# Six banks for the groups of the last batch, and another order of ScalarE's exponentials and copies

### Which function is being tuned?

```python
ctx_img, ctx_txt = context[:, :IMG_LEN], context[:, IMG_LEN:]
q = rms_norm(linear(x, q_w, q_b), norm_q_w).reshape(B, L, NH, HD)
k = rms_norm(linear(ctx_txt, k_w, k_b), norm_k_w).reshape(B, -1, NH, HD)
v = linear(ctx_txt, v_w, v_b).reshape(B, -1, NH, HD)
# k_img, v_img: the same from ctx_img with weights of their own
out = (attention(q, k, v) + attention(q, k_img, v_img)).reshape(B, L, DIM)
return linear(out, o_w, o_b)
```

### What does the change do?

For every batch, the first four groups are taken half by half: tiles 0 and 1 with `r` = 0, then both with `r` = 1. VectorE overwrites value tiles 0 and 1 only after four groups are weighed. ScalarE takes the first text exponential between the third and the fourth key projection of the image unit, and copies group 0 and handles the first key projection of the next batch ahead of the eighth exponential.

For the last batch, groups go over six PSUM banks and six buffers, in the order `LAST_ORDER`. VectorE copies groups 0 to 5 and then the odd ones, ScalarE the even ones from 6. A group is weighed four or five turns after it was turned.

```diff
--- before.py
+++ after.py
@@ -110,7 +110,23 @@
 
     u = max(u for u in range(UNITS) if FIRST_GROUP[u] <= n)
     i = n - FIRST_GROUP[u]
+    if n < 4:
+        return n % 2, n // 2
     return FIRST_TILE[u] + i // 2, i % 2
+
+
+LAST_ORDER = ([(t, r) for r in range(2) for t in range(6)] + [(t, r) for t in range(6, VT) for r in range(2)])
+LAST_SLOTS = 6
+
+
+def last_engine(n):
+
+    return "v" if n < 6 or n % 2 else "a"
+
+
+def last_count(n):
+
+    return sum(last_engine(i) == last_engine(n) for i in range(n + 1))
 
 
 def bank_of(parity, u, i):
@@ -165,6 +181,8 @@
         slices = [spare[:, i, :].rearrange("p (f d) -> p f d", f=NF) for i in range(2)]
         pt = [sb(f"b_pt{i}", [P, 4, P]) for i in range(3)]
         rs_b = x[:, 0:C * L]
+        last_pt = pt + [raw[:, i * D:(i + 1) * D].rearrange("p (k n) -> p k n", k=4) for i in range(2)] + [
+            sq[:].rearrange("p a n -> p (a n)")[:, 0:D].rearrange("p (k n) -> p k n", k=4)]
         ident = sb("b_ident", [P, P])
         ones = sb("b_ones", [P, 1])
         kb = sb("b_kb", [P, 2, C])
@@ -181,6 +199,7 @@
         s_ps = [ps(f"b_s{i}") for i in range(4)]
         t_ps, o_ps = ps("b_t"), ps("b_o")
         n_ps, rs_ps = s_ps[3], s_ps[2]
+        last_ps = [t_ps, kv_ps[0], kv_ps[1], s_ps[0], s_ps[1], s_ps[3]]
         x_ps, q_ps, rq_ps, lv_ps, had_ps = s_ps[1], s_ps[0], s_ps[1], s_ps[0], s_ps[0:2]
 
         const_in, ctx_in, o_out = sem("b_const_in"), sem("b_ctx_in"), sem("b_o_out")
@@ -476,6 +495,14 @@
                     wait_from(act, pv_mm, NG * b + n - 2)
                     nc.scalar.copy(to[0:m], t_ps[0:m, :].rearrange("p (k n) -> p k n", k=4)).then_inc(pta_done, 1)
 
+                def last_copy(n):
+                    m = tile_shape(LAST_ORDER[n][0])[0]
+                    act.wait_ge(pt_mm, NG * (B - 1) + n + 1)
+                    if n >= LAST_SLOTS:
+                        act.wait_ge(pv_mm, NG * (B - 1) + n - LAST_SLOTS + 1)
+                    nc.scalar.copy(last_pt[n % LAST_SLOTS][0:m], last_ps[n % LAST_SLOTS][0:m, :].rearrange("p (k n) -> p k n", k=4)
+                                   ).then_inc(pta_done, 1)
+
                 def spread(b):
                     act.wait_ge(rs_mm, b + 1)
                     wait_from(act, oT_done, b)
@@ -500,7 +527,8 @@
                     for u in range(UNITS):
                         n0 = FIRST_GROUP[u]
                         for oc in range(C):
-                            keys(b, bb, u, oc)
+                            if u or oc or first:
+                                keys(b, bb, u, oc)
                             if oc == 1:
                                 if u + 1 < UNITS:
                                     high(b, u + 1, (UNITS * bb + u + 1) % 2)
@@ -508,7 +536,10 @@
                                     high(b + 1, 0, (UNITS * bb + u + 1) % 2)
                             if u and not first and oc % 2 and n0 + oc + 1 < NG:
                                 copy(b - 1, n0 + oc + 1)
-                            if u == 0 and not first and oc % 2 == 0:
+                            if u == UNITS - 1 and oc == 2:
+                                negate(b, 0)
+                                exp(b, 0, 0)
+                            if u == 0 and not first and oc == 2:
                                 copy(b - 1, oc)
                             if u == 0 and first and oc == 1:
                                 turned_x(0)
@@ -527,10 +558,12 @@
                             turned_x(b // 2 + 1)
                         if not first and GROUPS_OF[u] == 6:
                             copy(b - 1, n0 + 6)
-                    negate(b, 0)
-                    for p in range(NP):
+                    for p in range(1, NP):
                         if p == 4 and not first:
                             spread(b - 1)
+                        if p == NP - 1 and not last:
+                            copy(b, 0)
+                            keys(b + 1, 1 - bb, 0, 0)
                         exp(b, 0, p)
 
                 nc.scalar.dma_start(staged[:, 0, :], io["k_w"]).then_inc(w_in[0], 16)
@@ -546,13 +579,12 @@
                 high_w(1)
                 for b in range(B):
                     step(b, b % 2, last=b == B - 1)
-                copy(B - 1, 0)
-                copy(B - 1, 2)
                 negate(B - 1, 1)
                 for p in range(NP):
                     exp(B - 1, 1, p)
-                for n in range(4, NG, 2):
-                    copy(B - 1, n)
+                for n in range(NG):
+                    if last_engine(n) == "a":
+                        last_copy(n)
                 spread(B - 1)
 
             @block.vector
@@ -562,7 +594,7 @@
                     vt = FIRST_TILE[u] + t
                     dve.wait_ge(v_mm, VT * b + vt + 1)
                     if b:
-                        dve.wait_ge(pv_mm, NG * (b - 1) + FIRST_GROUP[u] + 2 * (t + 1))
+                        dve.wait_ge(pv_mm, NG * (b - 1) + (4 if vt < 2 else FIRST_GROUP[u] + 2 * (t + 1)))
                     dve.tensor_copy(V[0:m, vt, :], kv_ps[bank_of(bb, u, C + t)][0:m, :]).then_inc(v_done, 1)
 
                 def copy(b, n):
@@ -571,6 +603,18 @@
                     dve.wait_ge(pt_mm, NG * b + n + 1)
                     wait_from(dve, pv_mm, NG * b + n - 2)
                     dve.tensor_copy(to[0:m], t_ps[0:m, :].rearrange("p (k n) -> p k n", k=4)).then_inc(ptv_done, 1)
+
+                def last_copy(n):
+                    m = tile_shape(LAST_ORDER[n][0])[0]
+                    dve.wait_ge(pt_mm, NG * (B - 1) + n + 1)
+                    if n == 3:
+                        dve.wait_ge(lo_done, UNITS * B)
+                    if n == 5:
+                        dve.wait_ge(ssum_done, 3 * UNITS * B)
+                    if n >= LAST_SLOTS:
+                        dve.wait_ge(pv_mm, NG * (B - 1) + n - LAST_SLOTS + 1)
+                    dve.tensor_copy(last_pt[n % LAST_SLOTS][0:m], last_ps[n % LAST_SLOTS][0:m, :].rearrange("p (k n) -> p k n", k=4)
+                                    ).then_inc(ptv_done, 1)
 
                 def shares(b):
                     dve.wait_ge(eimg_done, NP * (b + 1))
@@ -742,11 +786,12 @@
                     step(b, b % 2)
                 for p in range(NP):
                     scores(B - 1, UNITS - 1, p)
-                copy(B - 1, 1)
-                copy(B - 1, 3)
+                for n in range(6):
+                    last_copy(n)
                 shares(B - 1)
-                for n in range(5, NG, 2):
-                    copy(B - 1, n)
+                for n in range(6, NG):
+                    if last_engine(n) == "v":
+                        last_copy(n)
                 outputs(B - 1)
 
             @block.tensor
@@ -946,6 +991,48 @@
                             last = pe.matmul(o_ps[HD * i:HD * i + HD, (2 * r + jj) * L:(2 * r + jj + 1) * L],
                                              V[0:real, t, head * HD:(head + 1) * HD],
                                              pt[(NG * b + n) % 3][0:real, i, jj * L:(jj + 1) * L],
+                                             start=n == 0 and jj == 0, stop=t == VT - 1,
+                                             skip_group_check=True)
+                    last.then_inc(pv_mm, 1)
+
+                def last_copied(n):
+
+                    done = pta_done if last_engine(n) == "a" else ptv_done
+                    pe.wait_ge(done, NG // 2 * (B - 1) + last_count(n))
+
+                def last_turn(n):
+                    t, r = LAST_ORDER[n]
+                    m, _, col = tile_shape(t)
+                    if n >= LAST_SLOTS:
+                        last_copied(n - LAST_SLOTS)
+                    elif n == 0:
+                        copied(pe, B - 2, NG - 1)
+                    elif n == 1:
+                        pe.wait_ge(v_done, VT * B)
+                    elif n == 3:
+                        pe.wait_ge(s_done, NP * UNITS * B)
+                    if t < SHARED:
+                        pe.wait_ge(etxt_done, NP * (B - 1) + 4 * r + 4)
+                    elif (t, r) == (SHARED, 0):
+                        pe.wait_ge(pimg_done, B)
+                    for i in range(4):
+                        last = pe.transpose(last_ps[n % LAST_SLOTS][0:m, i * P:(i + 1) * P], S[:, 4 * r + i, col:col + m], ident[:])
+                    last.then_inc(pt_mm, 1)
+
+                def last_weigh(n):
+                    t, r = LAST_ORDER[n]
+                    real = tile_shape(t)[1]
+                    last_copied(n)
+                    if n == 0:
+                        wait_from(pe, oT_done, B - 1)
+                    if t == SHARED:
+                        pe.wait_ge(shared_in, 16 * B)
+                    for jj in range(2):
+                        for i in range(4):
+                            head = 8 * r + 4 * jj + i
+                            last = pe.matmul(o_ps[HD * i:HD * i + HD, (2 * r + jj) * L:(2 * r + jj + 1) * L],
```

(12 more changed lines are left out.)

### Where does the old version spend its time?

How to read it: one execution, slowest core, us unless ns; L and a number is a source line. 1 busy time by engine, 2 the same in 40 slices (tenths; PEclk the granted TensorE clock), 3 DMA queues, 4 the chain that set the end, 5 groups by cost and what they waited for, 6 DMA issues and landing times. The chain is left out here.

```text
span 2319.8 us, 51013 instructions
## 1 busy us (share of the span) xinstructions
PE 2185.1 (94%) x21341; PEld 1798.0 (78%) x21344; DVE 863.0 (37%) x2300; ACT 948.1 (41%) x1719; POOL 783.2 (34%) x603
## 2 busy tenths in 40 slices
PE   7999999999999999999999999999998567689999
PEld 6788888888888888888887888888886335477887
DVE  4333333333433333333333333333333367534121
ACT  3444443535253535262635344444534133344140
POOL 4433443333234333442433334334432004033140
PEclk9999999999999999999999999999998778699999
DMA  4111102111110111111111111111110400024120
GB/s 155 38 37 57 42 31 64 39 33 48 47 52 20 48 60 39 34 46 48 48 33 44 55 35 40 37 57 42 36 37 4 165 9 2 22 92 136 46 91 19
DMA packets 70997, 115.39 MB, mean 50 GB/s; under 512 B 47184, under 2 KB 48848, under 8 KB 68464
## 3 DMA queue, kind: packets, MB, share of 16 engines
q1 hardware_dynamic: 67216, 105.79, 14.3%
q10 hardware_dynamic: 3552, 6.34, 0.8%
HBM read 103.69 MB, written 8.42 MB: 48 GB/s over the span
## 5 line engine op out<-in xcount | busy, mean ns | idle before, releaser
L439 ACT ACTIVATE b_kT<-b_kv,b_kb 128x366 f32<-128x366 f32 (+2 forms) x320 | 169.4, 529 | 696.6 <-PE b_kv L775 665.6
L773 PE MATMUL b_kv<-b_hi,w_hi 128*128 128x366 f32 (+2 forms) x1280 | 430.2, 336 | 15.0 <-DVE w_lo L632 15.0
L774 PE MATMUL b_kv<-b_lo,w_hi 128*128 128x366 f32 (+2 forms) x1280 | 400.8, 313 | 0.0
L775 PE MATMUL b_kv<-b_hi,w_lo 128*128 128x366 f32 (+2 forms) x1280 | 398.8, 312 | 0.0
L566 DVE COPY b_V<-b_kv 122x512 f32<-122x512 f32 (+2 forms) x208 | 143.8, 691 | 572.2 <-PE b_kv L797 444.9
L795 PE MATMUL b_kv<-w_hi,b_hi 128*122 128x512 f32 (+2 forms) x832 | 353.3, 425 | 0.0
L598 DVE CUSTOM_DVE_ANT_0 b_S<-b_s,b_rb 128x366 f32<-128x366 f32 (+2 forms) x640 | 276.3, 487 | 196.6 <-PE b_s L906 195.0
L797 PE MATMUL b_kv<-w_hi,b_lo 128*122 128x512 f32 (+2 forms) x832 | 329.5, 396 | 0.0
L796 PE MATMUL b_kv<-w_lo,b_hi 128*122 128x512 f32 (+2 forms) x832 | 329.0, 395 | 0.0
L773 PEld LDWEIGHTS b_kv<-b_hi,w_hi 128*128 128x128 f32 x1280 | 243.3, 190 | 63.2 <-issue 56.3
L931 PE MATMUL b_t<-b_ident,b_S 128*123 128x128 f32 (+1 forms) x1664 | 259.5, 279 | 32.9 <-ACT b_pt L477 22.9
(11 more groups left out here) (180 smaller groups left out, 2995.2 us busy)
## 6 DMA issues: line engine op xcount, KB each, us to landing
b_raw<-in_ctx_txt SPq DMA_DIRECT2D x48, 732.0 KB, 4.1
f_wraw<-in_w_up_gate SPq DMA_DIRECT2D x32, 512.0 KB, 3.6
b_raw<-in_ctx_img SPq DMA_DIRECT2D x16, 516.0 KB, 3.6
b_raw<-in_ctx_txt SPq DMA_DIRECT2D x16, 512.0 KB, 3.8
b_spare<-in_q_w SPq DMA_DIRECT2D x7, 1024.0 KB, 5.8
b_spare<-in_w_down SPq DMA_DIRECT2D x8, 512.0 KB, 5.2
wd_spill<-b_spare SPq DMA_DIRECT2D x8, 512.0 KB, 5.9
f_wdraw<-wd_spill ACTq DMA_DIRECT2D x16, 256.0 KB, 3.3
```

The lines of the kernel that those rows point to most:

```text
L439: nc.scalar.activation(kT[:, oc, 0:n], k_ps[:, 0:n], ACT.Identity, bias=bias).then_inc(k_done, 1)
L773: pe.matmul(out, w_hi[:, w, c, o], h[:, c, :], start=c == 0, stop=False)
L774: pe.matmul(out, w_hi[:, w, c, o], l[:, c, :], start=False, stop=False)
L775: last = pe.matmul(out, w_lo[:, w, c, o], h[:, c, :], start=False, stop=c == C - 1)
```

### How long did it take before?

| what | value |
|---|---|
| median of 3 runs | 2325.35 us |
| profiled execution, its own time | 2321.6 us |
| its span | 2319.8 us |
| TensorE busy, 100 to 1600 us | 1481.8 us of 1500, granted clock 1.00 |
| TensorE busy, 1780 to 1800 us | 13.53 us of 20, granted clock 0.55 |
| TensorE busy, 1800 to 1820 us | 14.83 us of 20, granted clock 0.85 |
| VectorE / ScalarE busy over the span | 863.0 / 948.1 us |

### What was expected?

The prediction took TensorE to bound the kernel where the change acts. Savings of 15 us at the batch borders and 20.6 us in the last batch gave 2325.35 - 15 - 20.6 = 2290 us, range 2281 to 2303.

### What happened to the run time?

New time over old: 0.9761, so faster.

The kernel took 2271.83 us, the median of 4 runs (2269.7 to 2273.93), against 2325.81 us before (4 runs); the ratio is 0.9761 (0.9742 to 0.978).

A forecast was written before the change was run, and what follows sets the result against it.

The forecast's parts named there:

- the term for the borders of the batches: Batch borders: waits for ScalarE's copy of a turned group go at about 15 borders, 18 us, net 15 us saved.
- the term for the last batch: Last batch, first turn to sums' spread, 46.9 us before: six banks hide the copies behind TensorE, removing 20.6 us.
- a new wait for the norms: In each batch: the image unit's fourth square comes a microsecond later and the norms wait, up to 0.2 us a batch.
- a pair of groups at 2.02 us: Last batch at the high clock: two turns of 0.64 and 0.74 us of weighing; 13 pairs take 26.3 us.
- The forecast that the clock would hold: Last batch: with the 2.33 us wait gone, the clock should stay high, transposes taking 0.70 us instead of 1.22.
- the wait of 2.33 us behind the first turn: Last batch: the lower clock begins behind this wait; it goes because the first six groups need only exponentials done by then.

### Why the forecast had the direction and place right and the size wrong

**The main cause.** TensorE bounds this kernel, and the change removes its waits in two places: 15 waits for a copy at the borders of the batches, and in the last batch the wait for a copy at about every second turn (14 of 26). In the profiles the part up to the last scores gave 27.6 us and the last batch's stretch 25.8 us; the layers behind gave 3.6 us back. With the loop part alone the kernel took 2306.6 us against 2329.6 us before on the same chip, with the six banks alone 2299.4 us; the two gains add up to 53.2 us. Both mechanisms were forecast. What was mis-sized is the price of a wait: 35 us were forecast and about 54 us measured. The larger miss is the term for the borders of the batches, 12.6 us too small in the profiles; the term for the last batch was 5.2 us too small.

**The borders of the batches: 15 us forecast, 27.6 us found.** The forecast saw that ScalarE's copy of group 0 stood behind the exponentials, that the reordering would end it early enough, and that the waits would vanish. They did: 19.5 us in 15 waits before, none after. Four errors of size add up to the difference.
- It counted 18 us where the waits from 100 us on list 19.5: 1.5 us.
- It took off 3 us for a new wait for the norms, behind a square that ScalarE now does later. No such wait came at any border: 3 us.
- It priced a wait at its listed idle time. The distance from one batch's spread of the sums to the next fell from 107.92 to 107.05 us where a wait of 0.60 us went, and from 113.62 to 111.39 us where one of 1.88 us went (rows below). So each wait cost 0.27 to 0.35 us more than is listed, about 4.7 us over 7 short and 8 long waits. Part of this is that drawn ends overlap what follows: the key matmuls before a wait start 0.17 us apart and are drawn 0.33 us long, which hides 0.16 us of the gap. Another 0.10 us is lost in the first turn behind it, drawn with 0.70 us where it has 0.60 in a dense stream. The Trainium skill says in Perfetto Trace Analysis, "Tensor Engine Instruction", that the end of a matmul in the profile is "a model, not a measurement". The trace agrees: the listed idle time, taken from modelled ends, is short of what the start times show.
- It did not think of the clock. Behind two of the 1.9 us waits the granted clock was low until 3.4 us had gone (0.58 over the 4 us from 563 us), and the distance to the next spread was 115.16 us instead of 113.62, so 1.6 us each, 3.1 us.

15 + 1.5 + 3 + 4.7 + 3.1 is 27.3 of the 27.6 us of the profile.

The spreads of four batches before (the third distance holds a low piece of the clock) and of three after:

```profile
330.07 0.64 PE L963 MATMUL b_s<-b_ident,b_rsum 128*32 128x128 f32 x16
443.69 0.64 PE L963 MATMUL b_s<-b_ident,b_rsum 128*32 128x128 f32 x16
551.61 0.64 PE L963 MATMUL b_s<-b_ident,b_rsum 128*32 128x128 f32 x16
666.77 0.64 PE L963 MATMUL b_s<-b_ident,b_rsum 128*32 128x128 f32 x16
```

```profile
437.82 0.64 PE L1050 MATMUL b_s<-b_ident,b_rsum 128*32 128x128 f32 x16
544.87 0.64 PE L1050 MATMUL b_s<-b_ident,b_rsum 128*32 128x128 f32 x16
656.26 0.64 PE L1050 MATMUL b_s<-b_ident,b_rsum 128*32 128x128 f32 x16
```

**Which part of the reordering did it.** With the copy and the first key projection back behind the eighth exponential, seven waits of 0.78 us and one of 1.4 returned and the last scores began 7.0 us later. (The kernel took 2277.3 us, 0.9773 of the kernel before on its chip, against 0.9761 with the whole change; that difference alone is within noise.) With the copy in its new place but the first groups taken by tile, so that the second turn needs all eight exponentials, TensorE waited about 1.16 us at all 15 borders and the kernel took 2290.1 us, 18 us more. Two batches then take 221.2 us, hardly less than the 221.5 us of the kernel before, against 218.5 us with the whole change. The work put ahead of the last exponential delays it by some 1.4 us; that is free only because the second group no longer needs it. Moving the first exponential into its gap was not tried by itself.

**The last batch: 20.6 us forecast, 25.8 us found.** The forecast took a pair of groups at 2.02 us, two turns of 0.64 and 0.74 us of weighing, from rows of the kernel before at the high clock. After the change a pair takes 1.65 us: turns start 0.53 us apart and weighing takes 0.58 us. The step that failed is the reading of those rows: both spacings held time that the change was to remove. The 0.64 us were those of a turn behind a wait of 0.79 us, restart included; the same four transposes without a wait before them take 0.53. The 0.74 us ran from a weighing at 1813.07 us to the next turn at 1813.81, and that turn waited for ScalarE's copy of the group before, which ended at 1813.76. The wait is in no list, since the weighing was drawn as lasting nearly as long:

```profile
1813.17 0.59 ACT L477 COPY b_pt<-b_t 123x512 f32<-123x512 f32 x1 [2.27 <-PE b_t L931]
```

13 pairs at 0.37 us are 4.8 of the missing 5.2 us.

**How much of it was the clock.** The same sequence of waiting blocks, unchanged, took 50.2 us with a granted clock of 0.76 in the kernel before, and 58.3 us at 0.53 in the kernel with the loop part alone. With transposes of a constant put into TensorE's waits it took 46.6 us at 0.93. So at the high clock the old scheme would still need 44 to 45 us (an estimate from those three), and the six banks make it 24.4. Of the 25.8 us, some 20 are waits and restarts and 5 to 6 are the clock. Against the 58.3 us of the kernel with the loop part alone, the six banks gain 34 us. The forecast that the clock would hold came true in the profiled execution by luck. It held the wait of 2.33 us behind the first turn responsible, and that wait did go. It did not think of the wait of 2.06 us for the maxima of the last scores, which is still there after the change. Of the five profiled kernels with the six banks, two kept the high clock behind it and three did not: the one with the six banks alone, the one with the tiles in their plain order, and the one with the copy of group 0 back behind the last exponential, whose last batch is the same as in the whole change. The low clock lasted about 3.5 us there, with dense work behind it, and cost 1.2 us. Where waits of 0.78 us followed, in the kernel with the new order in the loop alone, it lasted nearly the whole 58 us. The Trainium skill describes a related case in TensorE: Matmul & The Clock Gate, "A second HAM failure mode: psum-queue depth-cycling": in one kernel, TensorE pauses briefly and often between groups of matmuls while it cycles through PSUM banks, and its clock goes back and forth between the two levels. The traces here agree in part: 0.53 was granted where turns waited for copies and 0.93 to 1.00 where they did not. But the low clock lasted and did not go back and forth, and the kernels that paused used one bank, while those that cycled through six did not pause.

**The order of the halves.** With six banks but the tiles in their plain order the kernel took 2274.9 us, 3 us more than the change and within noise of it, and the stretch 25.6 us instead of 24.4, the low clock behind the wait for the maxima included. With the halves in their new order and the same low clock, the stretch also took 25.6 us. The wait of 2.3 us at the second turn is gone in the kernel with the plain order too, although its second turn needs all eight exponentials, so the order of the halves was not needed for that. It went where the second turn got a bank of its own: with the six banks alone, ScalarE's exponentials in their old place and the second group in need of only four of them, no wait is listed there. With one bank and the exponentials earlier it shrank to 0.68 us (at the lower clock), which is the copy itself. Fewer than six banks were not tried.

**What took some back.** Self attention and the feed-forward layer are the same instructions in every kernel here, and took 493.1 us before, 496.7 after and 492 to 502 us in the experiments. The longer ones have the lower granted clock: 0.90 with 492.3 us, 0.88 with 496.7, 0.86 with 502.3. They start at another moment, and what decides on the clock there was not tested. The profiled execution of before was also about 4 us faster than its median (2321.6 against 2325.8 us), which is why the profiles differ by 49.8 us and the medians by 54; whether the other runs had more low clock at the borders has no trace to show it.

### What carries over to other kernels?

When TensorE is the bound, price a wait by the distance between start times of blocks with and without it, and not by its listed idle time: here 0.3 us came on top of each listed wait, and at times 1.6 us by the clock. Take the spacing of blocks that will run back to back from a place where they already do: a wait can hide behind the drawn end of the block before it. Moving an operation ahead in an in-order queue delays the one it overtakes, so look who waits for that one and move its need as well.

### What did the runs show of the hardware?

Waits of 1.9 to 2.1 us were sometimes followed by the low clock and sometimes not, with the same instructions around them. It came behind two of seven waits of 1.9 us in the loop of the kernel before, and behind the wait of 2.1 us before the last scores in some kernels and not in others. Single waits of 0.60, 0.78 and 1.16 us at the borders, with 100 us of dense work between them, were never followed by it in these traces.

Once the clock was low, dense work got it back in about 3.5 us. With a wait of 0.78 us in nearly every 4.2 us of work it lasted for some 24 us in the kernel before and some 54 us in the kernel with the loop alone. In the kernel before it came back although the waits went on, and then stayed high with them, so such waits do not decide it alone; what does was not found.

Transposes do not keep the clock down: the last batch ran at a granted 1.00, and of each pair of groups, 1.65 us, 1.07 us were turns. TensorE's drawn ends overlap the next start by up to half their length (matmuls 0.17 us apart are drawn with 0.33 us), so a listed wait is short of the time lost: by 0.27 us for one of 0.60 and by 0.35 us for one of 1.88.
